# Low parts of the row transform: from VectorE reading PSUM to GpSimd reading a copy in SBUF

**Trace summary.** One profiled execution on the slowest core, in us unless ns is written; L12 is line 12 of the kernel. 1 busy time (PEld: TensorE's weight loads), 2 busy tenths in 40 slices (PEclk: granted clock), 3 DMA queues, 4 the chain that ended last, 5 costly groups with the idle time before them and its releaser, 6 DMA issues.

```text
span 3023.3 us, 74919 instructions
## 1 busy us (share of the span) xinstructions
PE 2606.1 (86%) x30635; PEld 2233.5 (74%) x30635; DVE 2518.9 (83%) x3759; ACT 1607.1 (53%) x2075; POOL 1074.7 (36%) x821
## 2 busy tenths in 40 slices
PE   5999996433349999999999998999999899989999
PEld 2344433332348989989898998999899899989998
DVE  5777774532348999999999999999999999999998
ACT  4767673100125555556565555656556565655554
POOL 3344341000004434434343444434344434434343
PEclk9999998667769999999999999999999999999999
DMA  9999997999944645745565474546456554745563
GB/s 275 337 334 315 290 317 177 293 247 235 235 105 119 157 124 126 173 116 135 137 158 129 125 174 121 137 129 170 114 139 165 130 134 127 175 113 135 131 151 111
DMA packets 1223699, 530.02 MB, mean 175 GB/s; under 512 B 540248, under 2 KB 1211992, under 8 KB 1220312
## 3 DMA queue, kind: packets, MB, share of 16 engines
q1 hardware_dynamic: 1144628, 445.80, 57.2%
q10 hardware_dynamic: 77572, 71.31, 9.7%
q0 software_dynamic: 1184, 8.39, 0.7%
HBM read 370.25 MB, written 155.19 MB: 174 GB/s over the span
## 4 chain that ended last, share of the span: by engine, by line
issue 33%; POOL 21%; DVE 8%; PE 8%; ACT 0%; POOLq 0%; DVEq 0%; ACTq 0%
POOL b_vb L1206 13%; POOL b_m L1214 8%; PE ps L872 6%; DVE b_zl L1138 2%; PE ps L846 1%; PE ps L840 1%; DVE b_ob L1157 1%; DVE b_ob L1152 1%; DVE b_vb L1133 1%; DVE b_ob L1153 1%; DVE b_xm L1028 1%; DVE b_vb L1134 1%; ACT b_zh L973 0%; PE ps L820 0%; DVE b_xm L1038 0%
## 5 line engine op out<-in xcount | busy, mean ns | idle before, releaser
L1206 POOL TENSOR_TENSOR b_vb<-b_yb 128x512 f32<-128x512 f32 x512 | 545.8, 1087 | 1530.4 <-ACT b_yb L963 1406.7
L1138 DVE SCALAR_TENSOR_TENSOR b_zl<-b_vb,b_sc,b_zh 128x1024 f16<-128x1024 f32 x512 | 658.8, 1311 | 63.0 <-ACT b_zh L973 54.5
L872 PE MATMUL ps<-b_wh,b_zh 128*128 128x192 f16 (+2 forms) x6080 | 628.4, 240 | 63.3 <-DVE b_ob L1157 46.2
L973 ACT ACTIVATE b_zh<-b_vb,b_sc 128x1024 f16<-128x1024 f32 x512 | 576.3, 1145 | 190.0 <-DVE b_vb L1134 181.3
L872 PE MATMUL ps<-b_wl,b_zh 128*128 128x192 f16 (+2 forms) x6080 | 622.9, 239 | 0.0
L872 PE MATMUL ps<-b_wh,b_zl 128*128 128x192 f16 (+2 forms) x6080 | 622.8, 239 | 0.0
L872 PEld LDWEIGHTS ps<-b_wh,b_zh 128*128 128x128 f16 x6080 | 493.8, 98 | 120.1 <-DVE b_ob L1157 51.3
L963 ACT ACTIVATE b_yb<-ps 128x512 f32<-128x512 f32 x512 | 306.1, 599 | 492.1 <-PE ps L846 483.6
L872 PEld LDWEIGHTS ps<-b_wh,b_zl 128*128 128x128 f16 x6080 | 498.1, 98 | 24.5
L872 PEld LDWEIGHTS ps<-b_wl,b_zh 128*128 128x128 f16 x6080 | 498.1, 98 | 24.5
L1157 DVE SCALAR_TENSOR_TENSOR b_ob<-ps,b_sc,b_ob 128x512 f32<-128x512 f32 x512 | 382.7, 748 | 22.5 <-DVE b_ob L1153 0.9
(11 more groups left out here) (155 smaller groups left out, 2954.9 us busy)
## 6 DMA issues: line engine op xcount, KB each, us to landing
room<-x SPq DMA_DIRECT2D x256, 512.0 KB, 5.7
b_xt<-x SPq DMA_DIRECT2D x256, 512.0 KB, 6.6
out<-b_ob SPq DMA_DIRECT2D x256, 512.0 KB
b_om<-modes_o ACTq DMA_DIRECT2D x32, 512.0 KB, 6.6
modes_o<-m_o ACTq DMA_DIRECT2D x64, 192.0 KB
modes_x<-a_xc POOLq DMA_DIRECT2D x8, 1024.0 KB, 5.8
room<-L_conv_w_pos_r SPq DMA_DIRECT2D x4, 2048.0 KB, 24.2
room<-L_conv_w_pos_i ACTq DMA_DIRECT2D x4, 2048.0 KB, 22.6
```

The costliest lines, as they stand in the source:

```text
L872: last = nc.tensor.matmul(ps[:, CV + i, (row + q0) * C:(row + q1) * C], z[:, pair % RING, part, :], w[:, part, q0:q1, :].rearrange("p q o ...
L973: nc.scalar.activation(z_slot(zh, g), v_slot(g), ACT.Copy, scale=of("rstd", g // NY)).then_inc(z_hi, 1)
L1138: v.scalar_tensor_tensor(z_slot(zl, g), v_slot(g), of("rstd", g // NY), z_slot(zh, g), ALU.mult, ALU.subtract).then_inc(z_lo, 1)
L1206: nc.gpsimd.tensor_tensor(vb[:, g % 4, :, 0:2, :], cols[:, :, :, 0:PH], cols[:, :, :, 1:1 + PH], ALU.subtract)\
```

**Timings so far.**

| | before |
|---|---|
| median of 3 runs | 3026.22 us (3024.94 to 3027.34) |
| profiled execution | 3025.31 us |
| its span | 3023.3 us |
| TensorE busy | 2606.1 us (86%) |
| VectorE busy | 2518.9 us (83%) |
| ScalarE busy | 1607.1 us (53%) |
| GpSimd busy | 1074.7 us (36%) |

**Computes.**

```python
def _gn(v, G=32, eps=1e-5):      # mean and variance over H, W and the 2 channels of a group
    ...
    return ((g - m) / jnp.sqrt(s + eps)).reshape(v.shape)

# layer 0: spectral convolution on 32 x 32 modes at low and high kx
u_ft = jnp.fft.rfft2(u, axes=(1, 2))
top = _compl_mul2d(u_ft[:, :M1, :M2, :], w_pos)
bot = _compl_mul2d(u_ft[:, h - M1:, :M2, :], w_neg)
...
return jnp.fft.irfft2(out_ft, s=(h, w), axes=(1, 2)).astype(u.dtype)
# layer 1: 3 x 3 convolution, 64 to 64 channels, stride 1, padding 1
x = x + _L0_conv_ref(_gn(x), ...)
x = x + _L1_conv_ref(_gn(x), L1_conv_kernels, 0)
```

**Modification.** ScalarE first copies the PSUM bank (128 x 512, float32) to one new SBUF tile b_ts, then writes the high parts as before. GpSimd subtracts the high parts from the copy, in two instructions of 64 x 512, each followed by a wait for its own completion. The copy waits until the low parts of the bank before are made, since there is one tile. TensorE reuses a PSUM bank when the high parts are written. On GpSimd the work comes after the addition of the mean in its block, and ahead of the loop for the first eight banks. VectorE no longer takes part.

```diff
--- before.py
+++ after.py
@@ -694,6 +694,7 @@
         oc = sb("b_oc", [P, NKX, NKY])
         sc = sb("b_sc", [P, 56])
         th = sb("b_th", [P, H, C], F32R)
+        ts = sb("b_ts", [P, CT * HH])
         yb = sb("b_yb", [P, 2, 2, ZW])
         vb = sb("b_vb", [P, 4, 2, NP, PH])
         xt = sb("b_xt", [P, XU, 2, RC, C])
@@ -719,7 +720,7 @@
         sig_done, fro_ready, froot_ready = map(sem, ("sig_done", "fro_ready", "froot_ready"))
         mean_ready, mrow_done, om_fixed, next_ready = map(sem, ("mean_ready", "mrow_done", "om_fixed", "next_ready"))
         f_ready, next_wh_ready = sem("f_ready"), sem("next_wh_ready")
-        t_done, t_hi, t_lo = map(sem, ("t_done", "t_hi", "t_lo"))
+        t_done, t_kept, t_hi, t_lo, t_low_top = map(sem, ("t_done", "t_kept", "t_hi", "t_lo", "t_low_top"))
         y_done, y_evac, v_sum, v_diff = map(sem, ("y_done", "y_evac", "v_sum", "v_diff"))
         m1_evac, m1_ready = sem("m1_evac"), sem("m1_ready")
         z_hi, z_lo, conv_done, out_evac = map(sem, ("z_hi", "z_lo", "conv_done", "out_evac"))
@@ -811,9 +812,9 @@
                     pe.wait_ge(fro_ready, bn + 1)
                 first = bn == 0 and hf == 0
                 if first and q >= TB0:
-                    pe.wait_ge(t_lo, q - TB0 + 1 + GIVEN)
+                    pe.wait_ge(t_hi, q - TB0 + 1)
                 if not first and (hf == 1 or q >= 2):
-                    pe.wait_ge(t_lo, bn * NTB + (hf * NHB + q - 1) + GIVEN)
+                    pe.wait_ge(t_hi, bn * NTB + (hf * NHB + q - 1))
                 for i in range(CT):
                     for half in range(2):
                         c = CT * q + i + half * (C // 2)
@@ -948,7 +949,11 @@
             def t_high(bn, hf, q):
                 if q == 0 and bn > 0:
                     act.wait_ge(y_done, (bn - 1) * NY + (hf + 1) * (NY // 2) + YG)
-                act.wait_ge(t_done, bn * NTB + (hf * NHB + q + 1) + GIVEN)
+                n = bn * NTB + hf * NHB + q
+                act.wait_ge(t_done, n + 1 + GIVEN)
+                if n >= 1:
+                    act.wait_ge(t_lo, n + GIVEN)
+                nc.scalar.activation(ts[:, :], ps[:, S0 + t_slot(bn, hf, q), :], ACT.Copy).then_inc(t_kept, 1)
                 for half in range(2):
                     c = CT * q + half * (C // 2)
                     last = nc.scalar.activation(
@@ -1113,17 +1118,6 @@
                 step.end()
                 v.memset(sc[:, 47:48], 0.0).then_inc(next_ready, 1)
 
-            def t_low(bn, hf, q):
-                dve.wait_ge(t_hi, bn * NTB + (hf * NHB + q + 1))
-                rows = slice(hf * HH, (hf + 1) * HH)
-                for half in range(2):
-                    c = CT * q + half * (C // 2)
-                    mine, other = slice(64 * half, 64 * half + 64), slice(64 * (1 - half), 64 * (1 - half) + 64)
-                    last = v.tensor_tensor(th[other, rows, c:c + CT],
-                                           ps[mine, S0 + t_slot(bn, hf, q), :].rearrange("p (c h) -> p h c", c=CT),
-                                           th[mine, rows, c:c + CT].bitcast(F32), ALU.subtract)
-                last.then_inc(t_lo, 1)
-
             def sums(g):
 
                 dve.wait_ge(y_evac, g + 1 + YE)
@@ -1167,8 +1161,6 @@
             step = Chain(dve, bstep, 0, STEPS)
             for piece in pieces:
                 piece(0, step)
-            for q in range(NHB):
-                t_low(0, 0, q)
             for g in range(NF):
                 sums(g)
                 low(g)
@@ -1187,8 +1179,6 @@
                     sums(g)
                 for g in new:
                     low(g)
-                if t_bank_at(k):
-                    t_low(*t_bank_at(k))
                 take(k, 1)
                 piece = next_image_at(k, PIECES_AT)
                 if piece is not None:
@@ -1205,6 +1195,21 @@
                 cols = yb[:, g % 2, :, :].rearrange("p k (g e) -> p k g e", g=2)
                 nc.gpsimd.tensor_tensor(vb[:, g % 4, :, 0:2, :], cols[:, :, :, 0:PH], cols[:, :, :, 1:1 + PH], ALU.subtract)\
                     .then_inc(v_diff, 1)
+
+            def t_low(bn, hf, q, k=None):
+                n = bn * NTB + hf * NHB + q
+                pool.wait_ge(t_kept, n + 1)
+                pool.wait_ge(t_hi, n + 1)
+                if k is not None:
+                    pool.wait_ge(m1_ready, k + 1)
+                rows = slice(hf * HH, (hf + 1) * HH)
+                for half, landed in enumerate((t_low_top, t_lo)):
+                    c = CT * q + half * (C // 2)
+                    mine, other = slice(64 * half, 64 * half + 64), slice(64 * (1 - half), 64 * (1 - half) + 64)
+                    nc.gpsimd.tensor_tensor(th[other, rows, c:c + CT],
+                                                   ts[mine, :].rearrange("p (c h) -> p h c", c=CT),
+                                                   th[mine, rows, c:c + CT].bitcast(F32), ALU.subtract).then_inc(landed, 1)
+                    pool.wait_ge(landed, n + 1 + (GIVEN if half else 0))
 
             def add_mean(k):
                 pool.wait_ge(m1_evac, k + 1 + GIVEN)
@@ -1214,12 +1219,16 @@
                 nc.gpsimd.tensor_tensor(rows, rows, mrow[k // NB % 2][:, :].unsqueeze(1).broadcast_to([P, RB, C]), ALU.add)\
                     .then_inc(m1_ready, 1)
 
+            for q in range(NHB):
+                t_low(0, 0, q)
             for g in range(NF):
                 diffs(g)
             for k in range(NBLK):
                 for g in banks_at(k):
                     diffs(g)
                 add_mean(k)
+                if t_bank_at(k):
+                    t_low(*t_bank_at(k), k)
 
 
 _INS = ["x", "L0_conv_w_pos_r", "L0_conv_w_pos_i", "L0_conv_w_neg_r", "L0_conv_w_neg_i", "L1_conv_kernels"]
```

**Estimate beforehand.** The prediction took TensorE to bound the kernel where the change acts; plus 21 us at the start minus 12 us of removed stalls gave plus 9 us, 3035 us, range 3014 to 3105 us.

**Outcome.** Slower: a run takes 1.8% more time than it did.

The changed kernel takes 3081.98 us (median of 4, 3074.35 to 3082.78) against 3025.58 us for the kernel before in the same comparison (median of 4). It is slower by 56.4 us; the ratio is 1.018, with a 95% interval of 1.0163 to 1.0198, so the loss is clear of the noise and just under 2%.

The account below looks back on a forecast made before the run.

Parts of the forecast that it names:

- TensorE bounds the blocks with a bank, and relieving VectorE there brings nothing: Blocks with a row-transform bank: TensorE busy 67.00 of 67.00 us, VectorE 64.94; removing VectorE's subtractions alone brings nothing.
- The gain, put at 12 us: First such blocks of a run, where VectorE holds TensorE up: 1.5 us an image, with neighbouring stalls about 12 in all.
- The start, put at 21 us: Ahead of the loop: one staging tile makes eight banks serial rounds, ending near 925.5 instead of 904, 21 us later.
- the forecast 4.6: One prologue round: copy 0.60, two high parts 1.18, GpSimd pair 2.6, with handovers about 4.6 us.
- The loop through GpSimd fits in 8.0 of 8.4 us, so nothing is lost there: Steady blocks: low parts, differences, zh, copy, high parts take about 5.4 us plus the pair, 8.0 of 8.4, just fitting.
- The links beside the low parts: Loop in steady blocks without the GpSimd subtraction pair: about 5.4 us.
- The upper end, that a GpSimd subtraction of 2 us would cost some 80 us: Runs of eight blocks: at 2 us a strided subtraction the loop is 9.4 us, adding some 80 us after slack.

**Why the prediction was right in direction and 47 us short.**

The measured 3082 us (3025.6 before) lie inside the predicted 3014 to 3105 us, and slower was the likelier side, but the likeliest time, 3035 us, was a sum of plus 21 and minus 12. The measured 56.5 us between the two profiled executions are plus 24.7 at the start, plus 34.3 in the loop, and minus 2.5 in the unchanged phases ahead. The loop's 34.3 us are a gain of 19.6 us, which the change brings when GpSimd's addition of the mean is cut to an eighth in both kernels, and a loss of 53.9 us, which it brings only beside the full addition.

**The main cause.** Each image has two runs of eight blocks that make a bank of the row transform, blocks 0 to 7 and 19 to 26. There the change puts the low parts between GpSimd's work for one block and that for the next, so the next block's differences and its addition of the mean come later, and the addition falls beside zl. zl is VectorE's 128x1024 instruction for the low half of the split values; it reads two tiles in SBUF, as do the GpSimd instructions beside it. Before, the addition started 0.77 us behind the start of ScalarE's transfer of the block's first product and met zl for 0.3 us at most in such blocks; after, it met zl for more than half a microsecond, mostly for nearly 1 us, behind each of the 120 low parts that the loop makes, and zl took up to 2.07 us in place of 1.28 and held up the first low part, 1.97 us in place of 1.51. VectorE did not start zl earlier: zl waits for ScalarE's high half zh, and starts 1.2 us behind its start in both kernels.

With the mean addition cut to an eighth, the changed kernel fell from 3082 to 3005 us. Its loop gained 76.8 us by that, the loop of the kernel before 22.9 us by the same cut: the difference is the 53.9 us. With GpSimd kept busy as long by writes that read nothing the changed kernel took 3016.6 us, and zl kept its 1.28 us. So of the 76.8 us, 64.6 are the overlap of reads and 12.2 the length of GpSimd's work. How the 12.2 us divide between the two kernels was not measured; even if all of them belong to the change, 41.7 of the 53.9 us are the overlap.

The Trainium skill, page "SBUF — State Buffer", section "Who interferes with whom", states it: a VectorE instruction with two SBUF inputs contends with a GpSimd instruction that reads SBUF, and not with one that only writes. These traces agree: 1.28 us beside the writes, 2.05 beside the addition. The section "SBUF: two separate sides" of the same page of the Trainium skill says that the one that starts first keeps the shared ports and the other fully blocks; here zl overlapped the addition by 0.97 us and grew by 0.77, so somewhat less.

**TensorE bounds the blocks with a bank, and relieving VectorE there brings nothing: held** for blocks 1 to 7, which took the same 8.4 us before and after, although VectorE's busy time fell by 103 us in all. Blocks 22 to 26 took 8.6 us, for the reason given below for the loop through GpSimd.

**The gain, put at 12 us: mechanism right, size low.** Blocks 19 and 20, where VectorE still works off the next image's scales, took 18.6 us less over the seven images that have such work.

**The start, put at 21 us: right, slightly short.** With one tile for the copy, the eight banks made ahead of the loop go one after the other. A round of copy, high parts and low parts took 4.95 us against the forecast 4.6, because the pair of GpSimd subtractions took 3.0 us and not 2.6. The stretch grew by 24.7 us, and with the first eight banks given back to VectorE the kernel took 3056.7 us, 25.3 less.

**The loop through GpSimd fits in 8.0 of 8.4 us, so nothing is lost there: this step failed.** The ring of dependent steps (low parts, differences, zh, the next copy and high parts, low parts again) took 8.66 us. The links beside the low parts were put at 5.4 us and measured 5.1. The low parts were mis-sized, 3.56 us a pair against 2.6. Of this 0.4 to 0.5 us is the strided subtraction itself (1.51 to 1.53 us each where nothing disturbs it, sized from other GpSimd instructions of 1.02 to 1.30), and 0.5 us the overlap with zl, for which the sum had no term. Without the overlap the round was 8.24 us and did fit. The lag looks small at 0.28 us a block, but it is gathered over eight blocks and comes due where TensorE's own need falls to 7.2 us: the block behind the first run took 9.4 to 10.6 us in seven of the eight images (8.3 in the first), and there zl met both the addition and the differences (2.05 us each).

**The upper end, that a GpSimd subtraction of 2 us would cost some 80 us: half right.** The range held the result through this end, and its reason covers only a part. The instructions did run at 1.78 us each in the runs of blocks, and the loss came. But with the addition cut to an eighth they ran at 1.53 us, and the changed kernel's loop was 19.6 us shorter than that of the kernel before with the same cut. The overlap itself was in no term. The trace of the kernel before held a sign of it: the mean addition ended 0.3 us after zl had started, that zl took 1.39 us in place of 1.28, and whatever delayed GpSimd would make them overlap more.

That this ring is the cause by itself did not hold up either. With the low parts put behind the next differences, which takes them out of it, the kernel took 3084.5 us: zl then grew to 4.51 us a pair and the mean addition to 2.14. And the copy on ScalarE, alone in the kernel before, cost 11.6 us where 0 to 5 were expected. Its mechanism was not found. If it costs the changed kernel as much, that price is already inside the 19.6 us, which are a net gain.

**What to carry to other kernels.**

Before work moves from VectorE to GpSimd, list which VectorE instructions read two operands from SBUF and which GpSimd instructions read at all, and see from the timeline whether they will overlap after the move. Work added to GpSimd pushes back all that stands behind it there, and may push it into a VectorE instruction that it used to miss. Size a GpSimd instruction from one with the same access pattern, and compare the whole ring of dependent steps with the bound of the block that has the least work, not only with that of the block in which the new work stands. One tile between two engines makes a serial chain of whatever was a pipeline; ahead of this loop nothing hid it.

**What the runs showed of the hardware.**

- zl on VectorE (128x1024, two SBUF inputs) took 1.28 us alone, 2.05 where GpSimd's mean addition ran for another 0.97 us beside it, 2.29 where a GpSimd low part ran for another 1.21 us, and 1.28 beside GpSimd memsets. The distribution in the changed kernel (ns, least/median/most):

```profile
L1132 DVE SCALAR_TENSOR_TENSOR b_zl<-b_vb,b_sc,b_zh x512: 1271/1284/2067, 931.2 to 3067.9; 128x1024 f16<-128x1024 f32 x171
```

- A VectorE instruction on one element in each partition took 1.14 us in five of its eight runs in the kernel before and never over 0.20 us with the mean addition cut to an eighth.
- The instruction that started first kept its length: the mean addition 1.28 us with zl starting 0.31 us into it, the low parts 3.14 us a pair when zl started into them. The one that started later was lengthened.
- GpSimd's subtraction of 64x512, whose first input steps by 128 elements and whose other operands lie in runs of four, took 1.53 us; that of 128x512 with contiguous rows took 1.04 us, so half the partitions did not make it faster and the pattern went with 47% more. The Trainium skill, page "GPSIMD Engine Reference", section "7. Performance pitfalls for Q7 kernels", states, for kernels on GpSimd's own cores, about 50% more for reads whose step is over 8 bytes; the trace agrees with it, though no run here changed the step alone.
- The phases ahead of the changed code ended up to 5 us apart between kernels in which they are the same (ScalarE's making of the high weights starts at 883.10 to 888.14 us), so differences of that size in a single trace say nothing.
